# Low-order half of an expert's hidden sums: added into the high sums by a float32r product with the identity, instead of turned on TensorE and added on VectorE

## The edit

The low sums of a w1 half now go to a bank of their own (2 or 3) and ScalarE copies each half's 80x256 sums to `a_r`, in float32r. TensorE multiplies each 80x128 block of `a_r`, as the stationary operand, by a float32r identity of 80 columns, and accumulates into the high part of `two_parts`, still open in PSUM. Two such products follow the second w1 half of a step, two the first w2 half after it (for the first step of an expert they lie in s1). VectorE then reduces the two parts of one half by one operation, once for each half; ScalarE's copy of the high parts to `hid` and the two additions go. The gelus of a step are issued in two pairs.

```diff
+        a_r = sb("a_r", [SLOTS, TOK], F32R)
+        ident_r = sb("ident_r", [SLOTS, SLOTS], F32R)
...
-        a_sb = late_part(1344, [HALF], rows=SLOTS)
...
-        turned = ps[:, 3, 0:4 * SLOTS].rearrange("p (j s) -> p j s", j=4)
...
                 for k in range(STEPS):
                     first = FIRST_HALF["w1", k]
-                    if n == first + 3:
-                        act.wait_ge(w_used, NHALF * e + first + 2 + SPLIT)
-                        nc.scalar.activation(a_sb, ps[0:SLOTS, 2, :], ACT.Copy).then_inc(a_copied, 1)
-                        act.wait_ge(hid_ready, STEPS * e + k + 1)
-                        nc.scalar.activation(hid_q, two_parts[:, :, :, 0, :], ACT.Copy).then_inc(part_copied, 1)
+                    for x in range(2):
+                        if n == first + x + 2:
+                            act.wait_ge(w_used, NHALF * e + first + x + 1 + SPLIT)
+                            act.wait_ge(a_turned, 2 * (STEPS * e + k) + x + 1)
+                            nc.scalar.activation(a_r[:, :], ps[0:SLOTS, 2 + x, 0:TOK], ACT.Copy).then_inc(a_copied, 1)
+                    for x in range(2):
+                        if n == first + ((5 + x) if k else 4):
+                            if k == 0:
+                                act.wait_ge(b1e_ready, e + 1)
+                            act.wait_ge(parts_added, 2 * (STEPS * e + k) + x + 3)
+                            for j in range(2 * x, 2 * x + 2):
+                                last = nc.scalar.activation(hid[:, j, :], hid[:, j, :], ACT.Gelu,
+                                                            bias=b1_e[:, 4 * k + j:4 * k + j + 1])
+                            if x == 1:
+                                last.then_inc(gelu_done, 1)
                     if n == first + (6 if k else 4):
-                        if k == 0:
-                            act.wait_ge(b1e_ready, e + 1)
-                        act.wait_ge(turned_added, STEPS * e + k + 2)
-                        for j in range(4):
-                            last = nc.scalar.activation(hid[:, j, :], hid[:, j, :], ACT.Gelu,
-                                                        bias=b1_e[:, 4 * k + j:4 * k + j + 1])
-                        last.then_inc(gelu_done, 1)
                         act.wait_ge(gelu_done, STEPS * e + k + 2)
                         nc.scalar.activation(hid_s[0][:, k % 2, :, :], hid, ACT.Copy).then_inc(hid_hi_done, 1)
...
                 for k in range(STEPS):
-                    if n == FIRST_HALF["w1", k] + 3:
-                        dve.wait_ge(part_copied, STEPS * e + k + 1)
-                        nc.vector.tensor_tensor(hid_q, hid_q, two_parts[:, :, :, 1, :], ALU.add).then_inc(parts_added, 1)
-                    if n == FIRST_HALF["w1", k] + (4 if k else 3):
-                        dve.wait_ge(a_turned, STEPS * e + k + 1)
-                        dve.wait_ge(parts_added, STEPS * e + k + 2)
-                        nc.vector.tensor_tensor(hid, hid, turned, ALU.add).then_inc(turned_added, 1)
+                    for x in range(2):
+                        if n == FIRST_HALF["w1", k] + ((3 + x) if k else 3):
+                            dve.wait_ge(hid_ready, STEPS * e + k + 1)
+                            dve.wait_ge(a_turned, 2 * (STEPS * e + k) + x + 2)
+                            nc.vector.tensor_reduce(hid_q[:, x], two_parts[:, x].rearrange("p j h s -> p j s h"), X, ALU.add)\
+                                .then_inc(parts_added, 1)
                     if n == FIRST_HALF["w1", k] + (6 if k else 4):
                         dve.wait_ge(hid_hi_done, STEPS * e + k + 1)
                         nc.vector.tensor_tensor(hid_s[1][:, k % 2, :, :], hid, hid_s[0][:, k % 2, :, :].bitcast(F32),
...
-            dve.sem_inc(parts_added, 1)
-            dve.sem_inc(turned_added, 1)
+            dve.sem_inc(parts_added, 2)
...
+            pool.wait_ge(pads_set, 4)
+            nc.gpsimd.tensor_copy(ident_r[:, :], ident[0:SLOTS, 0:SLOTS]).then_inc(pads_set, 1)
...
+            pe.sem_inc(a_turned, 1)
...
-            def turn_lows(e, q):
-
-                pe.wait_ge(a_copied, STEPS * e + q + 1)
-                pe.wait_ge(turned_added, STEPS * e + q + 1)
-                for j in range(4):
-                    last = turn(turned[:, j, :], a_sb[:, j * P:(j + 1) * P], ident[0:SLOTS, 0:SLOTS])
+            def add_lows(e, q, x):
+
+                pe.wait_ge(a_copied, 2 * (STEPS * e + q) + x + 1)
+                for j in range(2):
+                    last = mm(two_parts[:, x, j, 0, :], a_r[:, j * P:(j + 1) * P], ident_r[:, :], start=False, stop=True,
+                              skip_group_check=True)
                 last.then_inc(a_turned, 1)
...
                 if kind == "w1":
-                    if x == 0:
-                        pe.wait_ge(parts_added, STEPS * e + k + 1)
+                    pe.wait_ge(parts_added, 2 * (STEPS * e + k) + x + 1)
+                    if k == 0:
+                        pe.wait_ge(combT_ready, x + 1)
                     for i in range(2 * NC):
                         j, c = i // NC, i % NC
                         last = mm(two_parts[:, x, j].rearrange("p h s -> p (h s)"), hi[:, c, j * P:(j + 1) * P],
-                                  xs_hl[:, c].rearrange("p h s -> p (h s)"), start=(c == 0), stop=(c == NC - 1))
+                                  xs_hl[:, c].rearrange("p h s -> p (h s)"), start=(i == 0), stop=(i == 2 * NC - 1), skip_group_check=True)
                         if i == 0:
                             pe.wait_ge(w_lo_done, NHALF * e + n + 1)
                         if i % 2 == 0:
-                            mm(ps[0:SLOTS, 2, x * TOK:(x + 1) * TOK], xs_hl[:, i // 2, 0, :], lo[:, i // 2, :],
+                            mm(ps[0:SLOTS, 2 + x, 0:TOK], xs_hl[:, i // 2, 0, :], lo[:, i // 2, :],
                                start=(i == 0), stop=(i == 2 * NC - 2))
...
                     for j in range(2):
                         if x == 1 and j == 1:
-                            turn_lows(e, 0)
+                            add_lows(e, 0, 1)
...
                 last.then_inc(w_used, 1)
-                for q in range(1, STEPS):
-                    if n == FIRST_HALF["w1", q] + 2:
-                        turn_lows(e, q)
+                for q in range(STEPS):
+                    if n == FIRST_HALF["w1", q] + 1:
+                        add_lows(e, q, 0)
+                    if n == FIRST_HALF["w1", q] + 2 and q > 0:
+                        add_lows(e, q, 1)
...
+            pe.wait_ge(pads_set, 5)
```

More of the change, by code:

```diff
@@ L311, in build @@
         gelu_done, b1e_ready = sem("gelu_done"), sem("b1e_ready")
-        part_copied, parts_added, turned_added = sem("part_copied"), sem("parts_added"), sem("turned_added")
+        parts_added = sem("parts_added")
         ga_hi_done, ga_stacked = sem("ga_hi_done"), sem("ga_stacked")
@@ L1308, in half @@
                 if kind == "s2" and x == 0:
-                    pe.wait_ge(parts_added, STEPS * e + STEPS + 1)
+                    pe.wait_ge(parts_added, 2 * (STEPS * e + STEPS) + 2)
                     pe.wait_ge(shid_ready, 2 * e + 2)
```

## The program it belongs to

```python
h = gelu(jnp.einsum('ecd,edf->ecf', buf, w1) + b1[:, None, :])
y = jnp.einsum('ecf,efd->ecd', h, w2) + b2[:, None, :]
...
sh = gelu(xt @ sw1 + sb1) @ sw2 + sb2
```

## Where the time went without the edit

| | before |
|---|---|
| three runs, median | 1204.83 us |
| profiled execution, time / span | 1204.73 / 1202.9 us |
| PE busy | 1167.9 us (97%) |
| PE weight load busy | 933.7 us (78%) |
| DVE busy | 930.7 us (77%) |
| ACT busy | 815.6 us (68%) |
| chain that ended last | PE 79%, DVE 11%, issue 4%, ACT 4% |

### Profiler output for the unedited kernel

One profiled execution on the slowest core, in us unless ns is written; L12 is line 12 of the kernel. 1 busy time (PEld: TensorE's weight loads), 2 busy tenths in 40 slices (PEclk: granted clock), 3 DMA queues, 4 the chain that ended last, 5 costly groups with the idle time before them and its releaser, 6 DMA issues.

```text
span 1202.9 us, 19781 instructions
## 1 busy us (share of the span) xinstructions
PE 1167.9 (97%) x7418; PEld 933.7 (78%) x7418; DVE 930.7 (77%) x955; ACT 815.6 (68%) x1009; POOL 2.2 (0%) x8
## 2 busy tenths in 40 slices
PE   4999999998999999999999999999999999999998
PEld 3447577777878888888879888978887897879876
DVE  5113344457799889978997999799889979997997
ACT  1110243335988688959877886889688868977894
POOL 0000000000000000000000000000000000000000
PEclk9999999999999999999999999999999999999999
DMA  7605100063699999999999999899999999999991
GB/s 256 258 1 209 71 1 1 1 210 94 232 359 377 332 306 365 374 311 325 362 371 285 354 372 346 303 355 378 324 310 366 373 300 332 371 361 303 358 369 72
DMA packets 239857, 332.15 MB, mean 276 GB/s; under 512 B 15755, under 2 KB 165598, under 8 KB 239056
## 3 DMA queue, kind: packets, MB, share of 16 engines
q1 hardware_dynamic: 239824, 331.70, 81.4%
HBM read 330.63 MB, written 1.05 MB: 276 GB/s over the span
## 4 chain that ended last, share of the span: by engine, by line
PE 79%; DVE 11%; issue 4%; ACT 4%; DMA 1%; DVEq 0%; SPq 0%; ACTq 0%
PE ps L1332 15%; PE ps L1320 12%; PE ps L1325 8%; PE ps L1336 8%; PE ps L1366 7%; PE ps L1347 7%; DVE w_lo L867 6%; PE ps L1232 4%; PE ps L1123 2%; PE ps L1094 2%; ACT w_hi L524 2%; PE ps L1202 1%; DVE x_sb L860 1%; PE ps L1170 1%; PE ps L1294 1%
## 5 line engine op out<-in xcount | busy, mean ns | idle before, releaser
L867 DVE TENSOR_TENSOR w_lo<-raw,w_hi 128x2048 fp32r<-128x2048 f32 x288 | 655.3, 2287 | 73.3 <-ACT w_hi L524 71.6
L524 ACT ACTIVATE w_hi<-raw 128x2048 fp32r<-128x2048 f32 x288 | 549.5, 1914 | 139.8 <-PE ps L1336 63.9
L1320 PE MATMUL ps<-xs_hl,w_hi 128*128 128x160 f32 x2048 | 322.0, 255 | 0.0
L1320 PEld LDWEIGHTS ps<-xs_hl,w_hi 128*128 128x128 f32 x2048 | 315.9, 188 | 5.2
L1325 PE MATMUL ps<-w_lo,xs_hl 128*80 128x256 f32 x1024 | 289.8, 283 | 2.5 <-DVE w_lo L867 2.5
L1325 PEld LDWEIGHTS ps<-w_lo,xs_hl 128*80 128x80 f32 x1024 | 154.7, 151 | 8.5 <-DVE w_lo L867 5.3
L1332 PE MATMUL ps<-w_hi,hid_hi 128*80 128x512 f32 x512 | 141.0, 397 | 0.0
L1336 PE MATMUL ps<-w_lo,hid_hi 128*80 128x512 f32 x512 | 138.5, 391 | 0.0
L1332 PE MATMUL ps<-w_hi,hid_lo 128*80 128x512 f32 x512 | 138.2, 391 | 0.0
L1336 PEld LDWEIGHTS ps<-w_lo,hid_hi 128*80 128x80 f32 x512 | 75.6, 148 | 41.9
L1332 PEld LDWEIGHTS ps<-w_hi,hid_lo 128*80 128x80 f32 x512 | 75.4, 148 | 42.1 <-DVE hid_lo L883 1.6
(11 more groups left out here) (250 smaller groups left out, 1296.9 us busy)
## 6 DMA issues: line engine op xcount, KB each, us to landing
raw<-in_L_ffn_w_dram SPq DMA_DIRECT2D x256, 1024.0 KB, 6.8
raw<-in_L_ffn_sw_dram SPq DMA_DIRECT2D x32, 1024.0 KB, 7.8
ring<-in_L_attn_Wout_dram SPq DMA_DIRECT2D x4, 2048.0 KB, 15.7
ring<-in_ctx_dram SPq DMA_DIRECT2D x2, 2048.0 KB, 9.3
ring<-in_L_attn_Wkvb_dram SPq DMA_DIRECT2D x1, 4096.0 KB, 24.2
ring<-in_L_attn_Wqb_dram SPq DMA_DIRECT2D x1, 3072.0 KB, 17.4
late<-in_L_ffn_wu_dram SPq DMA_DIRECT2D x24, 128.0 KB
arena<-in_L_attn_Wkva_dram SPq DMA_DIRECT2D x1, 1280.0 KB, 16.3
```

The source lines that it names most:

```text
L524: nc.scalar.activation(w_s[0][:, n % SPLIT, :], raw[:, n % RAW, :], ACT.Copy).then_inc(w_hi_done, 1)
L867: nc.vector.tensor_tensor(w_s[1][:, n % SPLIT, :], raw[:, n % RAW, :], w_s[0][:, n % SPLIT, :].bitcast(F32), ALU.subtract).then_inc(w_lo_d ...
L1320: last = mm(two_parts[:, x, j].rearrange("p h s -> p (h s)"), hi[:, c, j * P:(j + 1) * P], xs_hl[:, c].rearrange("p h s -> p (h s)"), star ...
```

## Timing with the edit

Change in run time: +1.7%.

The changed kernel takes 1226.49 us, median of four executions (1221.96, 1226.13, 1226.85, 1227.20), against 1205.11 us for the kernel before: a ratio of 1.0171, 95% interval 1.0155 to 1.0187. It is slower, by 21.4 us.

What follows compares the result with a forecast made beforehand. TensorE, busy 599.14 of 600 us, was taken to bound the kernel. Slower weight loads, about 9 us over 64 steps, less 2 to 3 us taken back, gave 1211 us, within 1203.5 to 1217 us; 70% slower.

Steps and rivals of the forecast that it cites:

- That TensorE sets the pace and leaves nothing to win back: Mid-kernel, 500 to 1100 us: TensorE busy 599.14 of 600 us, so lighter ScalarE or VectorE work brings next to nothing.
- The slower weight load: On TensorE, each small product: float32r load 189 ns against a transpose's 141; 0.14 us a step, about 9 us over 64 steps.
- three of four loads would show in full: In each step's four small products, three weight loads are not hidden by streaming, some 0.045 us more each.
- That lighter ScalarE work and overlapping waits give 2 to 3 us back: TensorE waits overlapping the added load time, and ScalarE's smaller copies, take back about 2 to 3 us.
- That the products would hide at their streaming time, the case for a faster kernel: Products pipeline at about 0.03 us each; a step's block falls 0.1 us, kernel near 1198 us; faster given 12%.

## Review

### Why the prediction was right in direction and wrong in size

The main cause of the slower time is the place of TensorE's code, more than the arithmetic of the change. In the profiled execution 12.1 of the 22.1 us that the span grew come from two rounds of the loop over the experts, which took 119.51 and 118.87 us where the others took 113.12; the other 10 us come from the change's own work and waits. In each of the two rounds TensorE stands still for about 4 us exactly where the loop jumps back, while its code is fetched again. In the 4.4 us after that the granted clock is 0.50 in the one and 0.62 on average in the other. The changed kernel has ten instructions more in that loop, for added waits, and it ends twelve instructions later in the program. Three runs show that this place decides. With the loop shortened to its old length the changed kernel took 1212.21 us, without a pause and with 22 packets of code fetched where the changed kernel has 40. With the loop at its full length but moved by 128 instructions it had no pause and 23 packets. And the kernel before, with nothing done to its loop but moving it by 16 instructions, took 1251.17 us where it takes 1204.92 (1.7 us of that for the added waits), with a pause of 5.0 to 5.2 us at each of six jumps back and 76 packets.

- **That TensorE sets the pace and leaves nothing to win back: right in the main, with a hole.** The prediction read 599.14 of 600 us busy and concluded that only the four small products of a step can matter. That holds for work; but a full engine also loses every wait that a change adds. This is the step that failed first: two such terms, the code fetched again and a wait of the shared expert, stood at nothing in the sum, and they measured 12.1 us in the profiled execution and about 5.8 us.
- **The code, not foreseen: 12.1 us in the profiled execution.** Every pause in the profiles went with nine packets more on the instruction queue: two pauses and 18 packets with the change, four and 36 with transposes in place of the products, six and 54 in the kernel before moved by 16. The Trainium skill, page "Runtime: NRT & Kernel Launch", section "Instruction fetch mechanics", says that TensorE's instruction memory takes 2048 instructions, is refilled in 16 KiB blocks of 256, and that a taken branch whose target lies outside the current window of two pages waits for a fetch. The trace agrees as to the block, 0.36 MB in 22 packets being 16.4 KB each, and as to the place of the pause: two packets start just ahead of it and seven follow in the round. An estimate from the block size on that page of the Trainium skill: nine blocks hold 2304 instructions, more than the whole loop; and if a block boundary lies between instructions 4304 and 4314, the loops that pause in some or all executions touch eight blocks and those that never do touch seven, in all eight programs of this case. That is inferred from where the loops lie; no trace shows the boundaries. The same page of the Trainium skill also speaks of only two cache lines; here a loop of 1634 instructions jumped back six times without a fetch, from 402.5 to 1091.8 us, and the measurement decides.
- **A wait of the shared expert, overlooked: 0.72 us a round.** The shared expert's second product may start when the sums whose bank it overwrites have been read. VectorE now reads them by two reduces, one for each half of the step, and the product waited for the second though it overwrites the first half's bank alone. From the start of the group of products ahead of it to its own start took 1.53 us instead of 0.92, 0.45 us of it idle. With the wait set to the first reduce, a round took 112.40 us instead of 113.12: 0.72 us, about 5.8 us over eight rounds.
- **The slower weight load: mis-sized.** The prediction gave the float32r load 0.14 us a step, 9 us in all. The loads do take 190 ns in the median (192 on average) instead of 141. But with transposes at the same places a round took 112.55 us instead of 113.12, only 0.57 us less. The shared expert's wait was 0.11 us a round longer in that run, so the products cost an estimated 0.68 us a round more than transposes, 0.085 us a step, or 5.4 us in all, some six tenths of the forecast. One step in the timeline agrees: the two pairs hold TensorE for 0.18 and 0.14 us where the one block of four held it for 0.24. The term that was mis-sized is that three of four loads would show in full. That it is the load, and nothing else in the product, that costs this is not shown by itself.
- **That lighter ScalarE work and overlapping waits give 2 to 3 us back: half of it, from waits alone.** In the kernel before, TensorE waited 0.17 us in each of seven rounds for the low weights that VectorE makes; with the change these waits are gone, about 1.2 us in all. ScalarE's busy time fell from 815.6 to 804.7 us, but no wait of TensorE for ScalarE stood in the loop that could have shrunk. The terms of an undisturbed round add up to its growth: 0.72 for the shared expert's wait and the estimated 0.68 for the products, less 0.17, are 1.23 us.
- **The range.** Without pauses the change costs some 10 us: 22.1 us less the 12.1 us of the two pauses. The changed kernel with its loop moved by 128 instructions says nearly the same: its span of 1226.1 us, less the 13.8 us by which its first product starts later, is 1212.3, 9.4 us above the 1202.9 of the kernel before. The forecast was 6 us, and its direction held for the terms that it had: with the shared expert's wait put right, an execution without a pause took 1207.80 us, about 3 us more than the kernel before. The measured 1226.49 us lies outside the 1203.5 to 1217 us because the largest term was missing. That the products would hide at their streaming time, the case for a faster kernel, did not come.

What stays open is why a loop that ends at instruction 4314 or 4316 of the program has its code fetched again in some executions and rounds and not in others, while one that ends at 4320 has it fetched at each jump back.

### What to carry to other kernels

On an engine that is busy without a gap, count what a change adds to its program as well as to its work: look at the queue for instructions and at the place of the jump back before crediting a slower time to the operation that was changed. When executions of one kernel differ by several us while its undisturbed rounds agree to within 0.04 us, read the length of a round from the trace and not the total, and move the loop by some instructions as a control. When one operation is split in two, ask of each wait on its count which of the two it needs.

### What the runs showed of the hardware that was not expected

- Moving an unchanged loop by 16 instructions took the kernel from 1204.92 to 1251.17 us, a ratio of 1.0389. A pause of 5.0 to 5.2 us made a round 7.6 to 8.3 us longer (119.5 to 120.2 us for 111.89); most of the rest goes with the lower clock after it, granted at 0.50 from 427 to 431 us in that kernel.
- Waits that are already met are not free even at the start: 128 more instructions of this kind (two waits in each) moved the first product from 4.13 to 17.91 us, and 16 from 4.12 to 5.81 us, 0.11 us for each instruction in both.
- A float32r product's weight load took 190 ns for the block that a float32 transpose loaded in 141 ns, but with the products in place of transposes a round of 32 of them was only 0.57 us longer, about 0.02 us for each.
